# First units prepared during the second group's offset convolution, sample batches of 3, 4 and 3, and the last convolution on sixteen 32 by 32 tiles

## What was changed

The buffer `weight` moves from `mixing` into the first group's part of `images`, beside `hats` and `rows`; `sampled` moves into the second group's part. GpSimd waits for the store of the first group's normalised image ahead of the second group's first chunk, and puts the preparation of units 0 and 1 between the chunks; ScalarE and SyncE do likewise. The batches are 3, 4 and 3 windows. The convolution of the samples has one matmul for each tap, pair of lines and image, in sixteen tiles of 32 by 32 with 224 columns, into four PSUM banks instead of two; loads of the residual and stores of the output go in four DMAs each instead of two.

```diff
-BATCH = 4
-NS = -(-NW // BATCH)
+BATCHES = ((0, 3), (3, 4), (7, 3))
+NS = len(BATCHES)
...
         hats = instead(P, IB * NW * SLOTS)
+        rows = instead(P, LY, 2, TAPS * PART)
+        weight = instead(OBACK, IB, NJ, NJ, LAT)
+        taken[0] = LEN
         sampled = instead(P, TAPS * LINE)
-        rows = instead(P, LY, 2, TAPS * PART)
...
+        SOON = NCH // 2 + 1
...
# SyncE
-                for h in range(2):
-                    sp.dma_start(x1_back[h * 2 * C:(h + 1) * 2 * C, a, :]...
+                for j in range(QUADS):
+                    sp.dma_start(x1_back[j * C:(j + 1) * C, a, :]...
...
+            sp.wait_ge(x1_ready, BUFS + G * NCH)
+            sp.wait_ge(g1_stored[0], 16)
             for a in range(2):
-                sp.wait_ge(x1_stored[a], 16 * (G * NCH // 2))
-            store_weights(0, range(IB))
-            weights_stored(0)
-            for ly in range(LY):
-                load_rows(0, ly)
-            for unit in range(2):
-                sp.wait_ge(reach_ready, NJ * (unit + 1))
-                load_offsets(unit + 2, unit)
+                sp.wait_ge(o_stored[a], 64 * (NCH // 2 + 1))
+            for unit in range(2):
+                load_strip(unit, unit)
+                load_offsets(unit, unit)
+            for n in range(NCH):
+                store_offsets(NCH + n, n % 2)
+                if n == SOON:
+                    store_weights(0, range(IB))
+                    weights_stored(0)
+                    for ly in range(LY):
+                        load_rows(0, ly)
+                    load_offsets(2, 0)
+            sp.wait_ge(g1_stored[1], 16)
+            for a in range(2):
+                sp.wait_ge(x1_stored[a], 16 * (G * NCH // 2))
+            store_weights(1, range(IB))
+            sp.wait_ge(reach_ready, NJ * 2)
+            load_offsets(3, 1)
             sp.wait_ge(conv_taken, BUFS + 2 * G * NCH)
             next_rows(0)
-            store_weights(1, range(IB))
...
# GpSimd (the loop before it now leaves out the second group of the second convolution)
-            pool.wait_ge(conv_done, BUFS + 2 * G * NCH)
-            complement(0)
-            weigh(0, range(IB), True)
-            cut(0, 0, 0, True)
+            pool.wait_ge(g1_stored[0], 16)
+            for n in range(NCH):
+                mix_lines(1, G - 1, n, n % 2, n == NCH - 1)
+                if n == 1:
+                    complement(0)
+                elif 2 <= n < 2 + IB:
+                    weigh(0, [n - 2], True)
+                elif n == 2 + IB:
+                    cut(0, 0, 0, True)
+                elif n == SOON:
+                    complement(1)
+                elif SOON < n <= SOON + IB:
+                    weigh(1, [n - SOON - 1])
             cut(0, 0, 1)
-            complement(1)
-            weigh(1, range(IB))
...
# ScalarE
+            act.wait_ge(blank_clear, 2)
+            for n in range(NCH):
                 if n == NCH - EARLY + 1:
                     store_normalised(G - 1)
                 copy_offsets((G - 1) * NCH + n, n % 2)
-            for unit in range(3):
-                reach_of(unit, unit % 2, unit == 0)
+                if n == 0:
+                    reach_of(0, 0, True)
+                elif n == SOON - 1:
+                    reach_of(1, 1)
...
             lay(0)
+            reach_of(2, 0)
+            act.wait_ge(g1_stored[1], 16)
             in_pairs(act, 0, DU - 3, work_ahead)
...
# VectorE
+            lay(0)
             mark_reach()
-            lay(0)
+            dve.wait_ge(g1_stored[1], 16)
             in_pairs(dve, 0, DU, work)
...
# TensorE, convolve_samples
-                    for half in range(2):
-                        for q in range(IP):
-                            r, c = slice(q * 2 * C, (q + 1) * 2 * C), slice(half * 2 * C, (half + 1) * 2 * C)
-                            mm = pe.matmul(ps[c, 4 + q, 0:HALF * W], w3[r, k, :],
-                                           some(sampled[r, :], k * LINE + (half * HALF + ky) * LAT + kx,
-                                                (LAT, HALF), (1, W)), start=(k == 0), stop=(k == TAPS - 1))
+                    for j in range(QUADS):
+                        for b in range(IB):
+                            r, c = slice(b * C, (b + 1) * C), slice(j * C, (j + 1) * C)
+                            mm = pe.matmul(ps[c, 4 + b, 0:LY * W], w3[r, k, b % 2 * C:(b % 2 + 1) * C],
+                                           some(sampled[r, :], k * LINE + (j * LY + ky) * LAT + kx,
+                                                (LAT, LY), (1, W)), start=(k == 0), stop=(k == TAPS - 1))
...
-                wait_hats(HALVES * JOBS * (unit + 1) + 3)
+                wait_hats(HALVES * JOBS * (unit + 1) + 4)
```

More of the change, by code:

```diff
@@ L68 @@
 LINE = (RU + LY) * LAT
-BATCH = 4
-NS = -(-NW // BATCH)
-RUN = BATCH * LX
+BATCHES = ((0, 3), (3, 4), (7, 3))
+NS = len(BATCHES)
+RUN = 4 * LX
 NP = LX // 2
@@ L82 @@
 BLANKS = -(-RU * DU * OROW // (P * BLANK))
-HALF = RU // 2
-X1_N = IP * HALF * PITCH
-OUT_N = IP * HALF * W
+X1_N = IB * LY * PITCH
+OUT_N = IB * LY * W
 GX, GY = 14, 7
@@ L237, in build @@
         turned = early[:, 0:NW * P].rearrange("p (w c) -> p w c", w=NW)
-        weight = mixing[0:OBACK, 0:JJ * IB * LAT].rearrange("p (b y x n) -> p b y x n", b=IB, y=NJ, x=NJ)
         out_sb = mixing[:, n_mixed:n_mixed + 2 * OUT_N].rearrange("p (a n) -> p a n", a=2)
@@ L254, in build @@
         x1_rows = x1_dram.rearrange("p (r w) -> p r w", w=PITCH)
-        x1_pairs = x1_dram.rearrange("(q p) n -> p q n", q=IP)
-        out_pairs = out.rearrange("(q e) c h w -> (e c) q (h w)", e=2)
+        x1_images = x1_dram.rearrange("(b c) n -> c b n", b=IB)
+        out_images = out.rearrange("b c h w -> c b (h w)")
         out_v = out.rearrange("b c h w -> (b c) (h w)")
@@ L367, in samples_of @@
         def samples_of(half, i, bank):
-            n = min(BATCH, NW - BATCH * i) * LX
+            first, n = BATCHES[i]
+            n *= LX
             src = sets[i % 2][:, bank:bank + 2, 0:TAPS * LY * RUN].rearrange(
                 "p k (t s x) -> p k t s x", t=TAPS, s=LY)[:, :, :, :, 0:n]
-            dst = some(sampled, (1 + bank) * LY * LAT + half * PART + i * RUN,
+            dst = some(sampled, (1 + bank) * LY * LAT + half * PART + first * LX,
                        (LY * LAT, 2), (LINE, TAPS), (LAT, LY), (1, n))
@@ L423, in _ @@
                 sp.sem_inc(o_stored[a], 64)
-                sp.sem_inc(out_stored[a], 32)
+                sp.sem_inc(out_stored[a], 64)
             R = H // 4
@@ L488, in _ @@
                 store_offsets(NCH - 2 + a, a)
-            with sp.Fori(NCH // 2, NCH) as j:
-                for a in range(2):
-                    store_offsets(2 * j + a, a)
             def load_strip(unit, a):
@@ L530, in load_x1 @@
             def load_x1(unit, a):
-                for h in range(2):
-                    sp.dma_start(x1_back[h * 2 * C:(h + 1) * 2 * C, a, :].rearrange("p (q n) -> p q n", q=IP),
-                                 x1_pairs[:, :, bass.ds((unit * RU + h * HALF) * PITCH, HALF * PITCH)]).then_inc(
+                for j in range(QUADS):
+                    sp.dma_start(x1_back[j * C:(j + 1) * C, a, :].rearrange("p (b n) -> p b n", b=IB),
+                                 x1_images[:, :, bass.ds((unit * RU + j * LY) * PITCH, LY * PITCH)]).then_inc(
                                      x1_landed[a], 16)
             def store_out(unit, a, g=None):
-                for h in range(2):
-                    pair = unit * QUADS + 2 * h - 1
-                    src = out_sb[h * 2 * C:(h + 1) * 2 * C, a, :].rearrange("p (q n) -> p q n", q=IP)
+                for j in range(QUADS):
+                    pair = unit * QUADS + j - 1
+                    src = out_sb[j * C:(j + 1) * C, a, :].rearrange("p (b n) -> p b n", b=IB)
                     if g is not None:
-                        own, skip, n = g, 0, 2
-                    else:
[L544 to L550, removed]
+                        own = g
+                    elif 0 <= pair < G * NR and pair % NR < NR - 1:
+                        own = pair // NR
+                    else:
+                        sp.sem_inc(out_stored[a], 16)
+                        continue
+                    dst = out_images[:, own * IB:(own + 1) * IB, bass.ds((pair - own * NR) * LY * W, LY * W)]
+                    sp.dma_start(dst, src).then_inc(out_stored[a], 16)
             def serve(unit, a, more, g=None):
@@ L578, in serve @@
                     store_weights(unit + 2, range(IP, IB))
+            sp.wait_ge(x1_ready, BUFS + G * NCH)
+            sp.wait_ge(g1_stored[0], 16)
             for a in range(2):
-                sp.wait_ge(o_stored[a], 64 * (G * NCH // 2 + 1))
-            for unit in range(2):
[L583 to L586, removed]
+                sp.wait_ge(o_stored[a], 64 * (NCH // 2 + 1))
             for unit in range(2):
                 load_strip(unit, unit)
+                load_offsets(unit, unit)
```

(36 more changed lines are left out.)

## The program it belongs to

```python
x = x + _L0_conv_ref(_gn(x), ...)   # 3x3 conv, 1x1 conv, batch norm, leaky relu, clip(0, 255)
x = x + _L1_conv_ref(_gn(x), ...)

def _gn(v):     # every image and channel is normalised by itself: 32 groups of one channel
    return (v - mean) / sqrt(var + 1e-5)

def _L1_conv_ref(x, w_off, b_off, w, b):
    offset = conv2d(x, w_off, b_off)      # 3x3, 18 channels: (dy, dx) for each of 9 taps
    # deformable 3x3 convolution: each tap reads x at its pixel + offset, bilinearly, zero outside
    sampled = bilinear_sample(x, base + tap + offset)          # 9 taps
    return einsum('kbhwc,ock->bohw', sampled, weight) + b
```

## Baseline

| | before |
|---|---|
| median of 3 runs | 1561.62 us (1557.60 to 1563.84) |
| profiled execution, own time | 1551.68 us |
| its span | 1549.7 us |
| TensorE busy (matmul) | 1294.0 us, 83% |
| VectorE, GpSimd, ScalarE busy | 845.3, 681.1, 596.8 us |
| mean granted TensorE clock | 0.935 of full speed |
| DMA share from 800 to 1400 us | 0.71 |

### Its profile

How to read it: one execution, slowest core, us unless ns; L and a number is a source line. 1 busy time by engine, 2 the same in 40 slices (tenths; PEclk the granted TensorE clock), 3 DMA queues, 4 the chain that set the end, 5 groups by cost and what they waited for, 6 DMA issues and landing times.

```text
span 1549.7 us, 62483 instructions
## 1 busy us (share of the span) xinstructions
PE 1294.0 (83%) x25692; PEld 823.4 (53%) x25693; DVE 845.3 (55%) x1276; ACT 596.8 (39%) x845; POOL 681.1 (44%) x510
## 2 busy tenths in 40 slices
PE   0899999805998999249999999999999999999932
PEld 0455455402333333147676777767677776767711
DVE  4565655466666444225565655556565555656552
ACT  1000000031120000236666666666666666665402
POOL 3554455204664554335455453545545354553000
PEclk9999999957999999659999999999999999999955
DMA  9900000074555426447677777767767776765100
GB/s 254 350 27 0 0 0 0 0 243 156 155 162 195 151 57 231 104 89 167 147 178 150 163 155 154 161 147 179 147 163 154 152 164 144 180 143 138 47 12 7
DMA packets 236839, 202.64 MB, mean 131 GB/s; under 512 B 183617, under 2 KB 203163, under 8 KB 236559
## 3 DMA queue, kind: packets, MB, share of 16 engines
q1 hardware_dynamic: 235614, 187.26, 49.5%
q10 hardware_dynamic: 528, 13.70, 2.1%
q0 software_dynamic: 672, 1.42, 0.3%
HBM read 102.82 MB, written 99.52 MB: 131 GB/s over the span
## 4 chain that ended last, share of the span: by engine, by line
PE 79%; DVE 9%; DMA 3%; issue 3%; ACT 2%; POOL 1%; SPq 1%; ACTq 1%; DVEq 0%; POOLq 0%
PE ps L1286 32%; PE ps L1325 15%; PE ps L1336 13%; PE ps L1346 13%; PE ps L1311 5%; DVE images L1133 4%; DMA early<-in_x 2%; DMA images<-in_x 1%; ACT reached L808 1%; DVE images L1138 1%; POOL mixing L718 1%; SPq L428 1%; DVE images L1071 1%; PE ps L1428 1%; ACT images L896 0%
## 5 line engine op out<-in xcount | busy, mean ns | idle before, releaser
L1286 PE MATMUL ps<-mixing,kernels 128*128 128x448 f32 (+1 forms) x1344 | 512.3, 544 | 95.8 <-POOL mixing L677 95.8
L1286 PEld LDWEIGHTS ps<-mixing,kernels 128*128 128x128 f32 (+1 forms) x1344 | 225.6, 168 | 381.2 <-issue 268.0
L677 POOL TENSOR_TENSOR mixing<-images 128x560 f32 (+1 forms) x224 | 274.4, 1256 | 326.0 <-PE ps L1286 173.3
L718 POOL TENSOR_TENSOR mixing<-reached 72x1080 f32<-72x1080 f32 x116 | 285.8, 2484 | 7.4 <-POOL reached L707 7.4
L1336 PE MATMUL ps<-images,early 32*32 32x108 f32 x18560 | 250.5, 263 | 22.9 <-DVE images L1138 20.5
L1336 PEld LDWEIGHTS ps<-images,early 32*32 32x32 f32 x18560 | 224.6, 103 | 63.3 <-issue 55.3
L700 POOL COPY windows<-strips 128x640 f32<-128x640 f32 x116 | 81.8, 737 | 394.3 <-PE ps L1311 373.5
L1325 PE MATMUL ps<-images,place_sb 36*128 36x180 f32 x2832 | 236.0, 320 | 16.6 <-ACT early L824 12.5
L1325 PEld LDWEIGHTS ps<-images,place_sb 36*128 36x128 f32 x2832 | 219.1, 188 | 27.2 <-issue 27.2
L1138 DVE COPY images<-ps 128x360 f32<-128x360 f32 x354 | 188.7, 533 | 51.1 <-PE ps L1325 21.2
L772 ACT ACTIVATE early<-ps,chan 128x448 f32<-128x448 f32 (+1 forms) x56 | 35.4, 632 | 455.6 <-PE ps L1286 445.6
(11 more groups left out here) (99 smaller groups left out, 502.5 us busy)
## 6 DMA issues: line engine op xcount, KB each, us to landing
w_scratch<-mixing SPq DMA_DIRECT2D x232, 151.9 KB
images<-w_scratch SPq DMA_DIRECT2D x232, 151.9 KB
strips<-g_scratch SPq DMA_DIRECT2D x29, 583.0 KB, 5.6
kernels<-x_scratch SPq DMA_DIRECT2D x58, 232.0 KB, 3.9
x_scratch<-images SPq DMA_DIRECT2D x28, 464.0 KB, 2.8
images<-in_x SPq DMA_DIRECT2D x8, 1568.0 KB, 15.6
early<-in_x SPq DMA_DIRECT2D x28, 448.0 KB, 3.8
out<-mixing SPq DMA_DIRECT2D x55, 224.0 KB, 3.0
```

Of the source, the lines that this page charges most:

```text
L677: nc.gpsimd.tensor_tensor(mixed[:, a, i, :].rearrange("p (r x) -> p r x", r=LINES), lines(images, g, n, one), lines(images, g, n, other), ...
L718: nc.gpsimd.tensor_tensor(weight[:, b, :, :, :], some(flat, (IB + b) * LAT, (0, NJ), (step, NJ), (1, LAT)), some(flat, b * LAT, (step, NJ) ...
L1286: mm = pe.matmul(conv_ps[a][0:m, i, :], kernel, mixed[:, a, i, ky * W // 2:ky * W // 2 + HALFC], start=(ky == 0), stop=(ky == 2))
```

## A guess before measuring

TensorE was taken as nearly always busy in the loop over units, with ScalarE's distances limiting the gain. 1561.6 less 45 for the loop and 22 between the stages gave 1495 us, range 1460 to 1527.

## Timing with the edit

Faster: a run takes 3.6% less time than it did.

| | before | after |
|---|---|---|
| median of the runs | 1562.73 us (4 runs) | 1506.96 us (1500.56 to 1510.01, 4 runs) |
| profiled execution, its span | 1551.68, 1549.7 us | 1506.18, 1504.2 us |
| TensorE matmul busy | 1294.0 us | 1269.3 us |
| DMA share | 0.71 (800 to 1400 us) | 0.77 (700 to 1300 us) |

The ratio is 0.9641, 95% interval 0.9599 to 0.9682: 56 us less. The profiled execution of before (1551.68 us) was faster than all of its timed runs (1557.60 us at least), so the two traces account for 45.5 us only.

The account below looks back on a forecast made before the run.

Parts of the forecast that it names:

- the price of the early preparation: Between the stages: weights, rows and windows made earlier, 44 us gained less about 16 and some 5, 22 us net.
- Forecast for the loop: Loop over units: 26 units gain 1.3 us each, the last three about 3.5, together 45 us.
- The convolution doesn't give all it saves: Turns across a convolution: third batch waits for ScalarE's copy behind its distances; spacing 15.7 instead of 16.7 us, 1.0 gained.
- Its length: Convolution of the samples: 288 records at the sampling's 13.6 ns take 3.9 us, about 3.1 us less per unit.
- The last units, which have no distances: End of the unit loop: the last three units, without distances, gain about 3.5 us each.
- what was feared: Loop: 288 records take 7 us again and rows come 1.5 us late per unit, 1583 us; slower overall given 0.03.
- 0.3 us in the half without a convolution: Unit loop, the half without a convolution: the even batches gain 0.3 us.
- The gain: Between the stages: TensorE restarts some 4 us after the convolution, first unit gives back about 7; 44 us gained, clock included.
- The wait at the group boundary: Second group's first chunk: GpSimd waits for the first group's store while TensorE runs dry near 500 us, about 16 us lost.
- the lower clock and the wait for stored weights: Between the stages: some 5 us more lost for a lower clock and the wait for stored weights.

Follow-up runs that it names:

- thin transfers: The changed kernel, weight stores and row loads moving a ninth of their data and strip loads an eighth from unit 0 on: 1494.86 us, ratio 0.9560.

## Looking back

### Why the prediction was right, and where it missed

The kernel became 3.6% faster, 1507 us; forecast were 1495 us, with 1460 to 1527 as the range. Nine of the 12 us between the two are the step that failed, the price of the early preparation.

**Main cause.** The loop over units gives most of it. With the preparation alone the kernel took 1546.5 us, 0.8% less than before; the convolution in sixteen tiles and the even batches bring it to 1507, another 2.8%, about 43 us by the ratios. Put back one at a time, the old convolution cost 26 us and the old batches 11 (each of these differences is uncertain by some 8 us). Forecast for the loop were 45, and that the figures agree so well is partly luck. In the two profiled executions the loop gives only 28.9 us from the third turn to the last and 1.5 behind it; a unit gained 0.8 us across the convolution (forecast 1.0) and 0.4 in the other half (forecast 0.3). The profiled execution of before was 11 us faster than the median of its runs, and the one with the preparation alone was 8.9 us slower than it in the loop; where in the timed runs of before these microseconds lie, no trace shows.

**The convolution doesn't give all it saves.** This step held: the forecast was that ScalarE's distances, which start when GpSimd's weights end, would keep the first sample copy back, so that the spacing of the turns (the transposes at the end of each half unit) across a convolution would fall by 1.0 us and not by 3.1. It fell from 16.76 to 15.97, and to 15.6 in units without pauses. Making the distances on an eighth of the columns took some 12 us off the kernel and moved the earliest turn from 10.49 to 10.02 us behind the convolution's start. But the distances held back less than was forecast, since there was less to hold back: the convolution became 1.6 us shorter, and 1.1 of it arrived.

**Its length was mis-sized.** I took 13.6 ns for each matmul record (an fp32 matmul here leaves two) from the sampling, whose matmuls have 108 columns, and got 3.9 us for 288 records. With their 224 columns they take 5.43 us, 18.9 ns each, and no less when most bytes of the transfers are gone. It cost little, since ScalarE's copies came later still and set the pace with either length; without them the error would have been 1.5 us a unit. The last units, which have no distances, were forecast to gain 3.5 us, and even the best gained 2.0: 1.65 across the convolution, which fell to 15.09, and 0.4 in the other half. Of what was feared, neither came: the convolution did not stay at 7 us, and TensorE waited for no rows in the loop.

**The batches.** Forecast were 0.3 us in the half without a convolution; the spacing there fell from 10.38 to 9.99. With batches of 4, 4, 2 put back it was 10.37, and the kernel 11 us slower.

**The preparation was over-priced; this is the step that failed.** Forecast were 22 us net; alone it measured 13 (9 to 18 by the interval). The gain was nearly right: 44 forecast, 41.0 in the traces. (Of the 44 only 40 were worked out, 51 less 4 and 7; the rest was put down to the clock. And 44 less 16 and 5 is 23, not 22.) The wait at the group boundary was right too: 16 forecast, 14.8 measured. With GpSimd's wait for the first group's store moved behind the second group's fourth chunk, and the preparation of unit 0 two chunks later, it went and the second convolution ended 16 us sooner. Five of them were lost again up to the third turn, where the granted clock was 0.59 instead of 0.72.

But I allowed only 5 us for the lower clock and the wait for stored weights, and the second group's chunks took 138.3 us from first matmul to last, against some 128 at the 9.13 us a chunk of before: 10.5 us more. The two causes named are 8.4 of it: 4.8 us of waiting, and 3.6 that go with the lower clock, 0.50 from 515 to 520 us and 0.72 from 612 to 618. SyncE stores unit 0's weights and waits for them (the last landed after 6.5 us) ahead of the tenth chunk's offsets. GpSimd's weights of unit 1 wait for the same, and TensorE 4.8 us for GpSimd. The other 2.1 us were not forecast at all. The next offsets leave at 621.4 us, just behind the second group's image at 619.5, and land after 21.35 us; VectorE waits 8.5 us for them, TensorE 2.1. In the traces of before and after, the second convolution so ends 25.8 us later and 41.0 come back: 15 net.

**What nothing forecast.** In the sampling behind a convolution, and once the loop has run through once only there, TensorE pauses with no semaphore to wait for; I count starts of neighbouring matmuls over 100 ns apart inside a batch. They sum to 0.58 us a unit in the changed kernel's trace and 0.04 in that of before. I held them for a price of the 288 records. That fell: the old convolution with the new batches had none, but with the old batches 0.3 us. With most bytes of the transfers gone there were none behind any convolution, and the kernel was about 13 us faster. That points to the transfers, but not to how busy they keep the DMA engines, at least not to that alone. One unit of the changed kernel, the sampling behind the convolution and that of the other half (the first number behind the window is its length, the last but one the DMA share):

```profile
833.74:839.15 5.41, 5.38 (x321) 4.12 (x321) 3.04 (x3) 4.23 (x4) 0.00 (x0) 1.00 0.85 146
844.97:849.14 4.17, 4.17 (x321) 3.86 (x321) 1.89 (x2) 1.60 (x2) 3.19 (x2) 1.00 0.80 178
```

At nearly the same share the other half pauses in no unit but the first.

The Trainium skill ("Runtime: NRT & Kernel Launch", Instruction fetch mechanics) says that an engine's sequencer fetches its instructions by DMA, block by block, and that a taken branch out of its window forces such a fetch before execution goes on. The pauses here stand 2 to 5 us behind the start of the last matmul ahead of the jump back to the loop's start. But the trace does not bear a fetch at each of them out. Its records of instruction transfers, from 660 to 710 us, where the loop's body is run for the first time, and from 740 to 1300 us:

```profile
q8 instruction: 6, 0.10, 0.9%
```

```profile
q14 instruction: 3, 0.02, 0.0%
```

In the first pass six transfers stand between 663 and 705 us, and TensorE pauses there up to 2.2 us with no semaphore. From 740 to 1300 us there are three smaller ones on another queue for 21 units, and 17 of these units pause. So by these records it isn't the fetch, unless some are missing; what it is stays open, and so does how much the pauses vary between executions of one kernel: there is one trace each, and with all transfers the other changed kernels had 0.2 to 0.3 us a unit, and one of them none. The 11 us between the profiled execution of before and the median of its runs may be the same thing; that wasn't tried.

### What to carry to other kernels

Before pricing a faster step, look which other engine's work runs in its shadow: a step can't gain more than brings the next wait on that engine to light, and here the shadow was ScalarE's 5.7 us of distances. Work moved into a busy stage costs where it stands in a queue in order: put each wait right ahead of the first write that needs it (moved there, one wait gave back 10.7 us net in the traces). That a wait for a landing shouldn't stand ahead of a store that others need follows from the 4.8 us above; no run moved it. Take a record's price from matmuls with the same number of columns, not from shorter ones on the same tiles.

### What the runs showed of the hardware that I had not expected

- 288 records of 32 by 32 tiles with 224 columns took 5.43 us, 18.9 ns each, where 320 records of the same tiles with 108 columns take 4.2 to 4.3 us, 13 to 13.6 ns. Sixteen tiles need 302 ns for one record each; four tiles of 64 by 64 with 448 columns needed 390 ns before. Sixteen tiles are faster, 5.43 against 7.02 us, but not twice as fast.
- TensorE's pauses without a semaphore: 0.58 us a unit at a DMA share of 0.77 over the loop, none at 0.25 with thin transfers. The share alone doesn't set them: at 0.74 another kernel had none, at 0.72 a third had 0.3 us, each in one trace.
- Three stores of 84 KB, issued just behind a store of 6.7 MB on another queue (22.1 us; the same store of the other group took 17.8), landed after 21.35 us, and TensorE waited 2.1 us for them. Before, when the large store was issued at 596.0 us, TensorE waited for none.
